# Deferred softmax division, and half of the weight tiles transposed in blocks on VectorE, in a fused attention and spectral-filter kernel

**Trace summary.** How to read it: one execution, slowest core, us unless ns; L and a number is a source line. 1 busy time by engine, 2 the same in 40 slices (tenths; PEclk the granted TensorE clock), 3 DMA queues, 4 the chain that set the end, 5 groups by cost and what they waited for, 6 DMA issues and landing times.

```text
span 402.1 us, 6805 instructions
## 1 busy us (share of the span) xinstructions
PE 384.7 (96%) x2237; PEld 316.9 (79%) x2237; DVE 287.2 (71%) x555; ACT 242.4 (60%) x446; POOL 207.7 (52%) x151
## 2 busy tenths in 40 slices
PE   4969999999999999999999999999999999989996
PEld 2547688888888888888888888888888766679996
DVE  3769788869895989598868968885977434206564
ACT  1468667747774777566765756774776247464440
POOL 0076737825781587267636744682575131057560
PEclk9999999999999999999999999999999999999999
DMA  4910230010001001000100010001001335026786
GB/s 112 360 57 2 92 145 0 2 52 0 0 10 42 0 0 52 0 0 0 52 0 0 0 52 0 0 0 54 2 0 27 104 91 115 2 52 158 198 220 210
DMA packets 7647, 22.76 MB, mean 57 GB/s; under 512 B 1808, under 2 KB 2576, under 8 KB 7408
## 3 DMA queue, kind: packets, MB, share of 16 engines
q0 software_dynamic: 1952, 9.13, 9.7%
q1 hardware_dynamic: 4384, 12.77, 8.9%
q10 hardware_dynamic: 1296, 0.66, 0.6%
HBM read 14.17 MB, written 4.19 MB: 46 GB/s over the span
## 4 chain that ended last, share of the span: by engine, by line
PE 75%; DVE 9%; ACT 8%; issue 5%; DMA 1%; POOL 1%; DVEq 0%; ACTq 0%
PE PS L400 58%; PE PS L480 9%; PE PS L538 5%; ACT E L877 3%; PE PS L525 2%; DVE ETL L1176 2%; DVE NMX L1161 1%; ACT ETH L886 1%; DVE XTF L1125 1%; DVE HNL L1188 1%; DMA MISC<-in_misc 1%; ACT HNH L860 1%; DVE T L1198 1%; DVE GS L1094 0%; ACT E L908 0%
## 5 line engine op out<-in xcount | busy, mean ns | idle before, releaser
L1476 POOL TENSOR_TENSOR E<-E,RI 128x1024 f32<-128x1024 f32 x64 | 124.7, 1948 | 104.6 <-DVE RI L1166 104.6
L877 ACT ACTIVATE E<-PS,NMX 128x1024 f32<-128x1024 f32 x64 | 71.5, 1118 | 43.4 <-DVE NMX L1161 43.3
L886 ACT ACTIVATE ETH<-PS 128x512 fp32r<-128x512 f32 x128 | 69.6, 597 | 35.3 <-PE PS L480 34.9
L1161 DVE TENSOR_REDUCE NMX<-PS 128x1 f32<-128x1024 f32 x64 | 77.9, 1217 | 14.6 <-PE PS L400 14.5
L1176 DVE TENSOR_TENSOR ETL<-PS,ETH 128x512 fp32r<-128x512 f32 x128 | 82.0, 682 | 4.6 <-ACT ETH L886 3.8
L480 PE MATMUL PS<-MISC,E 128*128 128x128 f32 x512 | 67.4, 274 | 3.7 <-POOL E L1476 2.7
L480 PEld LDWEIGHTS PS<-MISC,E 128*128 128x128 f32 x512 | 58.7, 140 | 15.0 <-POOL E L1476 5.9
L400 PE MATMUL PS<-ETH,VH 128*128 128x512 f32 x128 | 54.2, 423 | 0.2 <-DVE ETL L1176 0.2
L400 PE MATMUL PS<-ETH,VL 128*128 128x512 f32 x128 | 50.3, 393 | 0.0
L400 PE MATMUL PS<-ETL,VH 128*128 128x512 f32 x128 | 50.0, 391 | 0.0
L400 PE MATMUL PS<-KH,QH 128*128 128x512 f32 x128 | 41.5, 405 | 1.7 <-ACT E L877 1.2
(11 more groups left out here) (187 smaller groups left out, 705.8 us busy)
## 6 DMA issues: line engine op xcount, KB each, us to landing
XTF<-in_xt SPq DMA_DIRECT2D x8, 512.0 KB, 3.3
GX<-X POOLq DMA_DIRECT2D x8, 512.0 KB, 4.6
X<-in_x SPq DMA_DIRECT2D x7, 512.0 KB, 8.0
out<-X SPq DMA_DIRECT2D x7, 512.0 KB, 4.7
ETH<-in_synh POOLq DMA_DIRECT2D x1, 1024.0 KB, 5.1
ETH<-in_gam POOLq DMA_DIRECT2D x1, 900.4 KB, 9.2
ANH<-in_anah POOLq DMA_DIRECT2D x1, 896.0 KB, 5.1
ANL<-in_anal POOLq DMA_DIRECT2D x1, 896.0 KB, 6.8
```

The source lines that it names most:

```text
L877: act.activation(E[:, (t % 4) * N:(t % 4 + 1) * N], s_bank(t), ACT.Exp, bias=NMX[:, t % 2:t % 2 + 1], accum_out=RS[:, t % 4:t % 4 + 1]).th ...
L886: act.activation(et[:, h, 4 * k:4 * k + 4, i * P:(i + 1) * P], bank(ET_BANK + k).rearrange("p (j n) -> p j n", j=4), ACT.Copy).then_inc(s[ ...
L1161: dve.tensor_reduce(NMX[:, t % 2:t % 2 + 1], s_bank(t), AX.X, ALU.max, negate=True)\
L1476: TT(e, e, RI[:, t % 4:t % 4 + 1].broadcast_to([P, N]), ALU.mult)\
```

**Timings so far.**

| quantity | before |
|---|---|
| median of 3 runs | 403.64 us (403.29 to 403.82) |
| span of the profiled execution | 402.1 us |
| PE busy | 384.7 us, 96% |
| DVE busy | 287.2 us, 71% |
| ACT busy | 242.4 us, 60% |
| POOL busy | 207.7 us, 52% |
| granted TensorE clock | 9 tenths or more in each of the 40 slices |

**Computes.**

```python
q = _conv1x1(hn, wq, bq).reshape(b, c, n)          # b = 8, c = 128, n = 1024, all float32
k = _conv1x1(hn, wk, bk).reshape(b, c, n)
v = _conv1x1(hn, wv, bv).reshape(b, c, n)
att = jnp.einsum('bci,bcj->bij', q, k) * c ** (-0.5)
att = jax.nn.softmax(att, axis=2)
out = jnp.einsum('bcj,bij->bci', v, att).reshape(b, c, h, w)
return x + _conv1x1(out, wp, bp)
```

**Patch.** The multiplication of each weight tile by its reciprocals is gone from GpSimd. The reciprocals (two per image, of 128 x 4) go to HBM and come back broadcast over the partitions as RB; VectorE multiplies the finished value products by RB and by the group norm's scale. GpSimd now makes the low part of that result.

Tiles 0, 1, 4 and 5 of an image are "moved": VectorE transposes their 32 x 32 blocks, SyncE's queue writes the result to HBM and reads it back with the blocks at their places, ScalarE makes the high part and GpSimd the low part. Tiles 0 and 1 are not moved in image 0, nor 4 and 5 in image 7, so 28 of the 64 tiles are moved. ETL gets another layout. E keeps two tiles of exponentials in place of four, the other two buffers hold transposed blocks. The orders of all engines are written anew.

```diff
+        FIRST_HALF, SECOND_HALF = (0, 1), (4, 5)
+        MOVED = FIRST_HALF + SECOND_HALF
+        def moved(b, t):
+            return (is_later(b) and t in FIRST_HALF) or (b_is_not_last(b) and t in SECOND_HALF)
...
+            def send(b, t):
+                sp.wait_ge(s["v_tb"], move(b, t) + 1)
+                sp.dma_start(away[MOVED.index(t)].rearrange("a j g n -> (a j) (g n)"),
+                             block_tile(t)).then_inc(d_sent[t], 16)
+            def fetch(b, t):
+                sp.wait_ge(d_sent[t], 16 * sent(b, t))
+                for g in range(4):
+                    sp.dma_start(raw_tile(t)[32 * g:32 * g + 32, :]
+                                 .rearrange("p (a n) -> p a n", a=4),
+                                 away[MOVED.index(t)][:, :, g].rearrange("a j n -> j a n"))\
+                        .then_inc(d_back[t], 16)
+            def send_sums(b, h):
+                sp.wait_ge(s["v_ri"], 2 * b + h + 1)
+                sp.dma_start(sums[h].rearrange("t p -> p t"), RI[:, 4 * h:4 * h + 4],
+                             allow_slow_non_contiguous=True).then_inc(d_ro[h], 16)
+            def fetch_sums(b, h):
+                sp.wait_ge(d_ro[h], 16 * b + 16)
+                sp.dma_start(RB[:, h * HALF:(h + 1) * HALF],
+                             sums[h].rearrange("(a t) p -> a (t p)", a=1).broadcast_to([P, HALF]))\
+                    .then_inc(d_rb[h], 16)
...
-            def transposes(b, t):
-                pe.wait_ge(s["g_scl"], TILES * b + t + 1)
+            def transposes(b, t, k):
+                if k == 0:
+                    pe.wait_ge(s["a_exp"], TILES * b + t + 1)
...
             def values(b, h, c, pv=PV_BANK):
                 if c == 0:
-                    pe.wait_ge(s["v_lo"], 16 * b + 8 * h + 8)
+                    pe.wait_ge(s["v_lo"], 2 * turn(b, 4 * h + 4))
+                    if moved(b, (FIRST_HALF or (8,))[0] if h == 0 else SECOND_HALF[0]):
+                        pe.wait_ge(s["g_lp"], move(b, 4 * h + 4))
...
+            def moved_hi(b, t):
+                act.wait_ge(d_back[t], 64 * b + (64 if t in SECOND_HALF else 0))
+                act.activation(eth_rows(t), raw_rows(t), ACT.Copy).then_inc(s["a_hp"], 1)
...
+            def turn_blocks(b, t):
...
+                dve.transpose(block_tile(t).rearrange("p (g j n) -> p j g n", g=4, j=TILES),
+                              e_tile(t).rearrange("p (j g n) -> p j g n", g=4, j=TILES))\
+                    .then_inc(s["v_tb"], 1)
...
+            def normalise(p, h, pv=PV_BANK):
...
+                dve.wait_ge(s["p_pv"], 2 * p + h + 1)
+                dve.wait_ge(d_rb[h], 16 * p + 16)
+                dve.wait_ge(s["g_x1"], 2 * p + 1)
+                STT(out=T[:, d_], in0=bank(pv), scalar=GAO[:, 0:1], in1=RB[:, d_],
+                    op0=ALU.mult, op1=ALU.mult).then_inc(s["v_on"], 1)
...
-            def scale(b, t):
-                pool.wait_ge(s["v_ri"], TILES * b + t + 1)
-                e = E[:, (t % 4) * N:(t % 4 + 1) * N]
-                TT(e, e, RI[:, t % 4:t % 4 + 1].broadcast_to([P, N]), ALU.mult)\
-                    .then_inc(s["g_scl"], 1)
+            def out_lo(p, h):
+                d_ = slice(h * HALF, (h + 1) * HALF)
+                pool.wait_ge(s["a_oh"], 2 * p + h + 1)
+                TT(HNL[:, d_], T[:, d_], HNH[:, d_].bitcast(F32), ALU.subtract)\
+                    .then_inc(s["g_ol"], 1)
+            def moved_lo(b, t):
+                pool.wait_ge(s["a_hp"], move(b, t) + 1)
+                low = ETL[:, t * N:(t + 1) * N].rearrange("p (s j n) -> p s j n", s=4, j=TILES)
+                TT(low, raw_rows(t), eth_rows(t).bitcast(F32), ALU.subtract)\
+                    .then_inc(s["g_lp"], 1)
```

TensorE's new order at the joint between two images, cut to what the prediction speaks of:

```diff
+                if cur:
+                    scores(b, 0)
+                if prev:
+                    values(p, 0, 3)
+                if cur:
+                    scores(b, 1)
...
+                if cur:
+                    scores(b, 2)
...
+                if prev:
+                    values(p, 1, 0)
+                    values(p, 1, 1)
```

More of the change, by code:

```diff
@@ L246, in attention_filter_kernel @@
         GAO = sb("GAO", [P, 1])
[L247 to L251, removed]
+        CONST = sb("CONST", [P, 4])
+        MINUS_HALF, ONE, PLUS_HALF, UNUSED = (CONST[:, i:i + 1] for i in range(4))
+        NMX, RS, RI = sb("NMX", [P, 2]), sb("RS", [P, TILES]), sb("RI", [P, TILES])
+        RB = sb("RB", [P, N])
         W1, B1, W2 = sb("W1", [NK, HID]), sb("B1", [HID, 1]), sb("W2", [HID, 3])
@@ L263, in attention_filter_kernel, with e_tile, b_is_not_last, is_later @@
         PS = ctx.enter_context(nc.psum_tensor("PS", [P, 8 * HALF], F32))
+        def e_tile(t):
+            return E[:, (t % 2) * N:(t % 2 + 1) * N]
+        FIRST_HALF, SECOND_HALF = (0, 1), (4, 5)
+        MOVED = FIRST_HALF + SECOND_HALF
+        FIRST_TURNED, LAST_TURNED = 2, 7
+        def moved(b, t):
+            return (is_later(b) and t in FIRST_HALF) or (b_is_not_last(b) and t in SECOND_HALF)
+        def b_is_not_last(b):
+            return not isinstance(b, int) or b < B - 1
+        def is_later(n):
+            return not isinstance(n, int) or n > 0
+        def turns_before(b):
+            return (TILES - len(MOVED)) * b + len(FIRST_HALF) if is_later(b) else 0
+        def turn(b, t):
+            return turns_before(b) + sum(not moved(b, i) for i in range(t))
+        def moves_before(b):
+            return len(MOVED) * b - len(FIRST_HALF) if is_later(b) else 0
+        def move(b, t):
+            return moves_before(b) + sum(moved(b, i) for i in range(t))
+        def buffer_before(t):
+            n = MOVED.index(t)
+            return MOVED[n - 2] if n >= 2 else [u for u in MOVED if MOVED.index(u) % 2 == n % 2][-1]
+        def sent(b, t):
+            return b + 1 if t in SECOND_HALF else b
+        def block_tile(t):
+            n = MOVED.index(t) % 2
+            return E[:, (2 + n) * N:(3 + n) * N]
+        def raw_tile(t):
+            return ETL[:, t * N:(t + 1) * N].bitcast(F32)
+        def raw_rows(t):
+            return raw_tile(t).rearrange("p (s j n) -> p s j n", s=4, j=TILES)
+        def etl_rows(h):
+            return ETL[:, h * TILES * HALF:(h + 1) * TILES * HALF]\
+                .rearrange("p (s j n) -> p s j n", s=16, j=TILES)
+        def eth_rows(t):
+            h, i = t // 4, t % 4
+            return ETH[:, :].rearrange("p (h j m) -> p h j m", h=2, j=TILES)\
+                [:, h, :, i * P:(i + 1) * P].rearrange("p j (s n) -> p s j n", n=32)
         eye = MISC[:, M_EYE:M_EYE + P]
@@ L323, in attention_filter_kernel @@
             p_gx a_gx p_rt a_rt p_r3 a_r3 p_v3 a_v3 v_gf p_vt a_vth v_vtl
+            v_tb a_hp g_lp
             a_kbh p_kh a_kh2 g_kx p_z v_o""".split()
         s = {n: sem(n) for n in names}
+        d_sent = {t: sem(f"d_sent{t}") for t in MOVED}
+        d_back = {t: sem(f"d_back{t}") for t in MOVED}
+        d_ro = [sem(f"d_ro{h}") for h in range(2)]
+        d_rb = [sem(f"d_rb{h}") for h in range(2)]
         d_kxx = [sem(f"d_kxx{n}") for n in range(B)]
+        away = nc.dram_tensor("away", (len(MOVED), 4, 32, 4, 2 * P), F32)
+        sums = nc.dram_tensor("sums", (2, 4, P), F32)
         block = ctx.enter_context(nc.Block())
@@ L381, in _, with image @@
                     .then_inc(s["d_xt"], 16)
+            def send(b, t):
[18 more added lines that the diff above has]
+                    .then_inc(d_rb[h], 16)
+            def image(b, cur, prev, nxt):
+                p = b - 1
+                if prev and moved(p, 5):
+                    send(p, 5)
+                if prev and moved(p, 4):
+                    fetch(p, 4)
+                if prev:
+                    fetch_sums(p, 0)
+                if prev and moved(p, 5):
+                    fetch(p, 5)
+                if prev:
+                    send_sums(p, 1)
+                    fetch_sums(p, 1)
+                if cur and prev:
+                    tokens(b)
+                if cur and moved(b, 0):
+                    send(b, 0)
+                if cur and moved(b, 1):
+                    send(b, 1)
+                if cur and moved(b, 0):
+                    fetch(b, 0)
+                if cur and moved(b, 1):
+                    fetch(b, 1)
+                if cur and moved(b, 4):
+                    send(b, 4)
+                if cur:
+                    send_sums(b, 0)
+            attention(image, sp)
             sp.wait_ge(s["g_vl"], 2 * B)
@@ L444, in group_norm_bias, with project @@
                     .then_inc(s["p_bv"], 1)
[L446 to L457, removed]
+            def project(of, w, h, done, base):
+                if base == 0 and not is_later(of):
+                    pe.wait_ge(s["v_hl"], h + 1)
+                elif base == 0:
+                    pe.wait_ge(s["g_hl"], 2 * of + h - 1)
+                if is_later(of) and h == 0:
+                    pe.wait_ge(s["a_exp"], TILES * of - (1 if base == 0 else 0))
```

(309 more changed lines are left out.)

351 lines of the change are left out of this document (165 added, 186 removed).

**Estimate beforehand.** The prediction took TensorE to bound the image loop: 403.6 us less 22.1 us for 28 tiles' transposes gives 381.5, plus 3 us allowed for new waits makes 384.5 us, with a range from 379 to 397 us.

**Outcome.** Slower: a run takes 14.3% more time than it did.

The kernel takes 460.86 us as the median of four runs (459.61 to 464.55), against 403.52 us before (also four runs); the ratio is 1.1435 (95% interval 1.139 to 1.148). It is 57 us slower.

What follows compares the result with a forecast made beforehand.

Steps and rivals of the forecast that it cites:

- TensorE bounds the loop: Image loop: TensorE is busy 39.93 of 40 us, so only work leaving TensorE shortens the loop.
- 28 tiles at 0.79 us save 22.1 us: TensorE's transposes: a tile's eight cost 0.79 us, so moving 28 tiles off TensorE takes away 22.1 us.
- VectorE and GpSimd have room: Per moved tile: VectorE saves 1.36 us for a transpose no dearer; GpSimd loses 1.95 us, gains about 2.6.
- New waits at the joint cost 3 us over the whole kernel: Between images: GpSimd's low parts, 5.2 us, nearly covered by 5.5 us of matmuls; 3 us includes TensorE's waits on exponentials.
- the division's replacement: GpSimd's division, 124.7 us in all, lies off the path; removing it gives nothing by itself, and TensorE gains no work.
- The rival: Seven image joints: HBM trip or GpSimd's low parts some 4 us late each, adding 28 us; chance of slower 0.09.

**Why the prediction was wrong.**

The prediction said 384.5 us, faster with a chance of 0.88; 460.86 us was measured. The main cause of the outcome is the trip of the reciprocals through HBM, which the change writes as 512 elements of 4 bytes for each half image. With that trip left out (so that nothing was divided by the row sums) the kernel took 378.3 us, and with the same trip laid out in 128 rows of 16 bytes 381.4 us: one layout of 2 KB costs 79.4 us, more than the whole 57.3 us that were lost.

- **TensorE bounds the loop, so its transposes are what counts.** Right. Without the trip an image took 34.15 us in place of 37.65, and TensorE's busy time over six images fell from 224.6 to 203.4 us.
- **28 tiles at 0.79 us save 22.1 us.** Right in kind, a little low: 21.2 us for the 24 tiles of those six images is 0.88 us a tile. Between two kernels with the new orders and without the trip, moving the tiles brought 30.0 us; against the kernel before, 4.6 us of that go to the new orders, which the prediction did not price.
- **VectorE and GpSimd have room.** Right. A block transpose took 1.24 us against the 1.36 us it replaced, GpSimd's low part 2.38 us against the 2.6 us assumed.
- **New waits at the joint cost 3 us over the whole kernel.** This is the step that failed. It allowed for tiles 4 and 5 coming late at the joint of two images, but priced GpSimd's low parts and not the transfers, and it took the division's replacement as free: the reciprocals' trip, 2 KB, was never given a duration. It took 8.5 us in the median where the same bytes in rows of 16 take 2.5, and it held up what was in flight beside it, so that a moved tile's write landed after 7.3 us in the median and not 2.9. At the joint looked at, tile 5's write took 9.6 us and tile 4's fetches some 9; ScalarE waited for both tiles ahead of the next image's exponentials and TensorE for those, 4.8 us there and 49.4 us at the seven joints. So the path was another as well: TensorE stopped at the next image's scores, for want of exponentials, and none of its waits was for the low parts of a moved tile, which the prediction had weighed against those scores.
- **The rival, a late way through HBM and late low parts at each of the seven joints, gave about 409 us.** It had the right place and the late way through HBM, not the cause of the lateness nor what waited for it, and too small a price: 4 us a joint, where the waits were 4.5 to 10.7 us. It lacked TensorE's clock: after such an idle stretch the clock was granted at 0.50 for some 6 us. Over the six images the loss against the kernel without the trip is 65.7 us, 46.5 of it idle time and 19.2 the same work at the lower clock.

That tile 5's delay is in the transfers and not in SyncE's order was seen when SyncE fetched tile 5 ahead of the reciprocals: its write still took 10.9 us and the kernel 484.0 us. With the 4-byte elements sent from ScalarE's queue besides, they took 15.2 us, tile 5's write 13.2 us and the kernel 520.9 us. With the trip kept and no tile moved the kernel took 429.5 us, 21.2 us more than with neither; there SyncE's order may play a part, as it issues the tokens' load behind its wait for the reciprocals, and that was not separated.

**What to carry to other kernels.**

Price every transfer that a change adds, look at its number of contiguous runs and not only at its bytes, and ask what else is in flight beside it: the 2 KB write was the smallest transfer of the loop and cost the most. Where an engine's fixed order puts a wait for a DMA ahead of work that TensorE needs, that DMA's delay is TensorE's, and a clock that falls behind it adds to it, here 19 us beside 46 us of idle time over six images. When a change with several parts loses, take them away one at a time and together: here moving the tiles was worth +31 us or -30 us, depending on the other part.

**What the runs showed of the hardware that was not expected.**

- A write of 128 x 4 floats to HBM took 8.5 us in the median as 512 separate 4-byte elements and 2.5 us as 128 rows of 16 bytes.
- Those elements slowed other transfers too: the 512 KB write of a tile took 7.3 us in the median of the kernel that has them and 2.9 us where they are left out or 16 bytes wide. From another engine's queue they left the median write at 2.9 us, but each of the seven writes of tile 5 took 12.9 to 13.4 us.
- After 4.8 us without work TensorE's granted clock read 0.59, 0.50, 0.50 and 0.70 in four windows of 2 us, although it was fully busy in the last three; two matmuls of 512 columns took 1.22 us at the restart, against 0.61 before it.
